# Work on the last two chunks split between the gap of two recurrences and the first 13 steps of the second

### What does this kernel compute?

```python
x = x + gru_like(cond, x)        # recurrence over 256 steps: gates r, z, candidate tanh
x = x + scan_layer(x, cond)      # below
x = x + lstm_like(x, c0=cond, h0=cond)   # recurrence over 256 steps: f, o, g
x = x + experts(x, cond)         # shared network + 2 of 4 experts, GELU

def scan_layer(x, h0):
    f, i = sigmoid(x @ Wf.T + bf), sigmoid(x @ Wi.T + bi)
    s = f + i + EPS
    f, i = f / s, i / s
    info = i * (x @ Wh.T + bh)
    log_f = cumsum(log(f + EPS), axis=1)
    padded = concatenate([0, log_f])
    scaling = exp(log_f[:, -1:] - padded[:, :-1])   # product of the decays from here to the end
    return cumsum(scaling * info, axis=1) + exp(log_f) * h0
```

### What was edited?

The last chunk gets a decay tile and a suffix tile of its own (`decay_last`, `suffix_last`). VectorE rounds the last chunk's x before it normalises the chunk before. In the gap it computes, of the last two chunks, only what enters the factors of the first chunk: the two suffix scans, the chunk product and the scan over the chunks; the norms of the last chunk are made for the forget gate alone, and `later_f` for the first chunk alone. The factors of the other chunks are computed after the first eight steps' x_parts. The initial values of the second recurrence's cell move from behind the first x_parts to places between the suffix scan, the norms and the guarded copy. The other 13 operations of the last two chunks go one into each of steps 0 to 12 of the second recurrence, between the scan that makes the cell state (`cells`) and the operation that makes the hidden state (`hh_`). The addition of the last decays is one of them and leaves step 13. ScalarE waits for `last_info` only before the gates that overwrite `c_c`, and loads the next table of functions after its last guarded copy, no longer before it.

```diff
--- the scalar engine
             guarded(decay_m[:, :, 1:]).then_inc(last_decay, 1)
-            act.wait_ge(last_info, 1)
             for n in range(3 * K):
                 act.wait_ge(last_psum, n + 1)
+                if L1_ORDER[n][0] == 2:
+                    act.wait_ge(last_info, 1)
                 gate1(n, P1_LAST).then_inc(last_gates, 1)
+            act.wait_ge(last_norm, 2)
+            guarded(decay_last[:, :, 1:]).then_inc(last_decay, 1)
             nc.scalar.preload_act_table(ACT.Gelu_apprx_tanh)
-            act.wait_ge(last_norm, 2)
-            guarded(decay_m[:, :, 1:]).then_inc(last_decay, 1)
--- the vector engine, between the recurrences
-            def last_tail(n, t):
-                then_wait(kept_carry())
-                dve.wait_ge(last_decay, n)
-                suffix_scan()
-                decay_scan()
-                then_wait(kept_scan())
-
+            dve.wait_ge(x1_hi_ready, T)
+            x1_lo(T - CH).then_inc(x1_ready, 1)
             normal().then_inc(last_norm, 1)
             dve.wait_ge(last_norm, 1)
             dve.wait_ge(last_gates, 1)
             new_info().then_inc(last_info, 1)
-            dve.wait_ge(last_info, 1)
-            dve.wait_ge(x1_hi_ready, T)
-            x1_lo(T - CH).then_inc(x1_ready, 1)
-            last_tail(1, T - 2 * CH)
-            then_wait(chunk_product(T // CH - 1))
-            kept_to_end(T - 2 * CH)
-            add_decay(T - 2 * CH)
-            decay_carry()
+            dve.wait_ge(last_decay, 1)
+            then_wait(suffix_scan())
+            chunk_product(T // CH - 1)
+            for cell, slot, value in ((cell_mul, 0, 0.0), (cell_mul, 3, -1.0), (cell_add, 0, 1.0)):
+                nc.vector.memset(cell[:, :, slot], value)
             n = K * B * (T // CH)
...
-            normal().then_inc(last_norm, 1)
-            dve.wait_ge(last_norm, 2)
-            dve.wait_ge(last_gates, 1 + 3 * K)
-            then_wait(new_info())
-            last_tail(2, T - CH)
-            nc.vector.tensor_tensor(later_f[:, :, 0:T // CH - 1],
-                                    later[:, 1:n + 1].rearrange("p (j c) -> p j c", c=T // CH)[:, :, 1:],
-                                    suffix_at(0)[:, :, 1:2].broadcast_to([P, K * B, T // CH - 1]), ALU.mult)
-            then_wait(kept_to_end(T - CH))
+            normal(slice(0, 1)).then_inc(last_norm, 1)
+            for slot in (1, 2):
+                nc.vector.tensor_scalar(cell_add[:, :, slot], flat(cond[:, :, :]), -1.0, None, ALU.mult)
+            nc.vector.tensor_scalar(halves(hh_), cond[:, :, :], 2.0, None, ALU.mult).then_inc(s_hi_ready, 1)
+            dve.wait_ge(s_hi_ready, 1)
+            nc.vector.scalar_tensor_tensor(halves(hl_), cond[:, :, :], 2.0, halves(hh_), ALU.mult, ALU.subtract)\
+                .then_inc(s_lo_ready, 1)
+            dve.wait_ge(last_decay, 2)
+            then_wait(suffix_scan(decay_last, suffix_last))
+
+            def later_factors(a, z):
+
+                return nc.vector.tensor_tensor(later_f[:, :, a:z],
+                                               later[:, 1:n + 1].rearrange("p (j c) -> p j c", c=T // CH)[:, :, a + 1:z + 1],
+                                               suffix_at(0, suffix_last)[:, :, 1:2].broadcast_to([P, K * B, z - a]), ALU.mult)
+
+            then_wait(later_factors(0, 1))
+
+            def last_chunks(t):
+
+                if t == 0:
+                    kept_carry()
+                if t == 1:
+                    decay_scan()
+                if t == 2:
+                    kept_scan()
+                if t == 3:
+                    kept_to_end(T - 2 * CH)
+                if t == 4:
+                    add_decay(T - 2 * CH)
+                if t == 5:
+                    decay_carry()
+                if t == 6:
+                    normal(slice(1, 2))
+                if t == 7:
+                    dve.wait_ge(last_gates, 1 + 3 * K)
+                    new_info()
+                if t == 8:
+                    kept_carry()
+                if t == 9:
+                    decay_scan(decay_last)
+                if t == 10:
+                    kept_scan(decay_last)
+                if t == 11:
+                    kept_to_end(T - CH, suffix_last)
+                if t == 12:
+                    add_decay(T - CH)
--- behind the first x_parts (a == 0)
                 if a == 0:
...
+                    then_wait(later_factors(1, T // CH - 1))
--- in step2, between the cell scan and hh_
                 if t > FIRST_UP:
                     hidden_high(t - 1)
+                last_chunks(t)
 
                 dve.wait_ge(c_tanh, t + 1)
--- in the loop of the second recurrence
-                    if t == N_TILES - 3:
-                        add_decay(T - CH)
                     add_hidden((t + 1) * TS, (t + 2) * TS)
```

More of the change, by code:

```diff
@@ L107, in build @@
         suffix = temp(K * B * (CH + 1) + 1)
+        decay_last, suffix_last = temp(K * B * (CH + 1)).rearrange("p (j t) -> p j t", t=CH + 1), temp(K * B * (CH + 1) + 1)
         chunk_f, chunk_one = (temp(K * B * (T // CH)).rearrange("p (j c) -> p j c", c=T // CH) for _ in range(2))
@@ L764, in _ @@
             nc.vector.memset(fma_m, 0.0)
-            for t in (decay_m, decay_a, info, kept, one_first, chunk_f, chunk_one):
+            for t in (decay_m, decay_last, decay_a, info, kept, one_first, chunk_f, chunk_one):
                 ins = nc.vector.memset(t[:, :, :], 0.0)
@@ L769, in _ @@
             nc.vector.memset(chunk_one[:, :, 0], 1.0)
-            nc.vector.memset(suffix[:, K * B * (CH + 1):], 1.0)
+            for t in (suffix, suffix_last):
+                nc.vector.memset(t[:, K * B * (CH + 1):], 1.0)
             nc.vector.memset(hs32, 0.0).then_inc(h_32_ready, 1)
@@ L822, in gate_inverse, with normal @@
                 return nc.vector.reciprocal(sum_c[:, k, :], sum_c[:, k, :])
-            def normal():
-                return nc.vector.tensor_tensor(norm_fi, fi_c, sum_c[:, None, :, :].broadcast_to([P, 2, K, CC]), ALU.mult)
+            def normal(gates=slice(0, 2)):
+                return nc.vector.tensor_tensor(norm_fi[:, gates], fi_c[:, gates],
+                                               sum_c[:, None, :, :].broadcast_to([P, len(range(2)[gates]), K, CC]), ALU.mult)
             by_b = lambda ap: ap.rearrange("p k (t b) -> p k b t", b=B)
@@ L834, in kept_carry, with kept_scan, suffix_scan, kept_to_end @@
                 return nc.vector.tensor_tensor(info[:, :, 1], info[:, :, 1], kept[:, :, CH], ALU.add)
[L836 to L842, removed]
+            def kept_scan(m=decay_m):
+                return nc.vector.tensor_tensor_scan(flat3(kept), flat3(info), flat3(m), 0.0, ALU.add, ALU.mult)
+            def suffix_scan(m=decay_m, to=suffix):
+                return nc.vector.tensor_tensor_scan(to[:, K * B * (CH + 1) - 1::-1], flat3(m)[:, ::-1],
                                                     flat3(one_first)[:, ::-1], 1.0, ALU.mult, ALU.add)
-            suffix_at = lambda n: suffix[:, n:n + K * B * (CH + 1)].rearrange("p (j t) -> p j t", t=CH + 1)
+            suffix_at = lambda n, of=suffix: of[:, n:n + K * B * (CH + 1)].rearrange("p (j t) -> p j t", t=CH + 1)
             def chunk_product(c):
                 return nc.vector.tensor_copy(chunk_f[:, :, bass.ds(c, 1)], suffix_at(0)[:, :, 1:2])
[L850 to L856, removed]
+            def kept_to_end(t, of=suffix):
+                return nc.vector.tensor_tensor(bufU[:, :, bass.ds(t, CH)], kept[:, :, 1:], suffix_at(1, of)[:, :, 1:], ALU.mult)
+            def decay_scan(m=decay_m):
+                return nc.vector.tensor_tensor_scan(flat3(decay), flat3(m), flat3(decay_a), 0.0, ALU.mult, ALU.add)
             def decay_carry():
@@ L967, in _ @@
             new_info().then_inc(last_info, 1)
-            dve.wait_ge(last_info, 1)
-            dve.wait_ge(x1_hi_ready, T)
-            x1_lo(T - CH).then_inc(x1_ready, 1)
-            last_tail(1, T - 2 * CH)
-            then_wait(chunk_product(T // CH - 1))
-            kept_to_end(T - 2 * CH)
-            add_decay(T - 2 * CH)
-            decay_carry()
+            dve.wait_ge(last_decay, 1)
[3 more added lines that the diff above has]
+                nc.vector.memset(cell[:, :, slot], value)
             n = K * B * (T // CH)
             nc.vector.memset(later_f[:, :, T // CH - 1], 1.0)
-            nc.vector.memset(later[:, n:], 1.0)
+            then_wait(nc.vector.memset(later[:, n:], 1.0))
             then_wait(nc.vector.tensor_tensor_scan(later[:, n - 1::-1], flat3(chunk_f)[:, ::-1], flat3(chunk_one)[:, ::-1],
```

### What did one profiled run look like?

One profiled execution on the slowest core, in us unless ns is written; L12 is line 12 of the kernel. 1 busy time (PEld: TensorE's weight loads), 2 busy tenths in 40 slices (PEclk: granted clock), 3 DMA queues, 4 the chain that ended last, 5 costly groups with the idle time before them and its releaser, 6 DMA issues.

```text
span 1199.2 us, 57413 instructions
## 1 busy us (share of the span) xinstructions
PE 1086.1 (91%) x24190; PEld 995.4 (83%) x24190; DVE 966.4 (81%) x5050; ACT 603.2 (50%) x2836; POOL 0.2 (0%) x4
## 2 busy tenths in 40 slices
PE   6888988898898889888459999999999999999996
PEld 6777877787787778777359999999999999999996
DVE  6688888888888888887878888887888887877778
ACT  3444444444444444443336666566656665656574
POOL 0000000000000000000000000000000000000000
PEclk7555555555555555555559999999999999999999
DMA  6010111011011101100000000000000000000002
GB/s 208 16 30 16 30 30 30 16 30 29 16 30 29 30 16 29 30 16 12 23 2 3 4 3 3 3 3 3 3 3 4 3 3 3 3 3 3 3 3 71
DMA packets 10450, 23.88 MB, mean 20 GB/s; under 512 B 1992, under 2 KB 4688, under 8 KB 10192
## 3 DMA queue, kind: packets, MB, share of 16 engines
q1 hardware_dynamic: 9760, 20.14, 5.8%
q10 hardware_dynamic: 432, 0.08, 0.0%
HBM read 18.12 MB, written 2.10 MB: 17 GB/s over the span
## 4 chain that ended last, share of the span: by engine, by line
PE 78%; DVE 13%; ACT 5%; issue 3%; DMA 0%; ACTq 0%; DVEq 0%
PE bank L322 27%; PE bank L512 15%; PE bank L521 14%; PE bank L300 9%; PE bank L482 6%; PE bank L476 6%; DVE hs L811 4%; ACT pre L657 4%; ACT gr L646 1%; DVE rh_hi L928 1%; DVE X L1231 1%; DVE X L1003 1%; PE bank L394 1%; DVE stage L1063 1%; ACT tcell L700 1%
## 5 line engine op out<-in xcount | busy, mean ns | idle before, releaser
L322 PE MATMUL bank<-hs,early 128*128 128x8 f16 x4080 | 186.4, 169 | 54.3 <-DVE hs L811 51.6
L521 PE MATMUL bank<-Sh,early 128*128 128x256 f16 x1136 | 230.4, 273 | 4.9 <-DVE early L1090 4.9
L512 PE MATMUL bank<-early,Sh 128*128 128x128 f16 x2272 | 233.2, 220 | 0.5 <-DVE early L1033 0.5
L322 PEld LDWEIGHTS bank<-hs,early 128*128 128x128 f16 x4080 | 148.6, 105 | 94.4 <-DVE hs L811 89.4
L512 PE MATMUL bank<-early,Sl 128*128 128x128 f16 x1136 | 204.4, 220 | 0.0
L512 PEld LDWEIGHTS bank<-early,Sh 128*128 128x128 f16 x2272 | 182.9, 98 | 1.0 <-DVE early L1033 0.6
L723 ACT ACTIVATE early<-bank,eb1s 128x128 f32<-128x128 f32 x568 | 171.1, 357 | 17.7 <-PE bank L512 12.1
L476 PE MATMUL bank<-h_parts,Sl 128*128 128x8 f16 x3072 | 151.1, 167 | 20.6 <-DVE h_parts L1069 19.3
L476 PEld LDWEIGHTS bank<-h_parts,Sl 128*128 128x128 f16 x3072 | 125.5, 97 | 37.9 <-DVE h_parts L1069 31.6
L521 PE MATMUL bank<-Sl,early 128*128 128x256 f16 x568 | 154.8, 273 | 0.0
L695 ACT ACTIVATE stage<-fg_sum 128x64 f32<-128x64 f32 x256 | 74.3, 290 | 153.1 <-DVE fg_sum L1053 152.1
(11 more groups left out here) (147 smaller groups left out, 2271.5 us busy)
## 6 DMA issues: line engine op xcount, KB each, us to landing
stage<-in_split SPq DMA_DIRECT2D x32, 384.0 KB, 3.2
out<-rows_last SPq DMA_DIRECT2D x16, 128.0 KB, 2.4
X<-in_xT SPq DMA_DIRECT2D x3, 512.0 KB, 12.7
pre<-in_c SPq DMA_DIRECT2D x1, 768.0 KB, 4.5
pre<-in_w SPq DMA_DIRECT2D x1, 768.0 KB, 6.7
pre<-in_u SPq DMA_DIRECT2D x1, 768.0 KB, 7.9
early<-in_eb SPq DMA_DIRECT2D x1, 640.0 KB, 3.8
X<-in_xT SPq DMA_DIRECT2D x1, 384.0 KB, 10.5
```

The costliest lines, as they stand in the source:

```text
L322: last = nc.tensor.matmul(psum[:, m, :], w[:, gate, k, m * P:(m + 1) * P], a[:, k * B:(k + 1) * B], start=False, stop=False, skip_group_ch ...
L512: last = nc.tensor.matmul(out_, w[:, m, cols], x[:, h, k, :], start=k == 0 and n == 0, stop=k == K - 1 and n == 2)
L521: last = nc.tensor.matmul(acc, part[:, t % 3, j, :], w[:, m, f * D:(f + 1) * D], start=f == 0 and n == 0, stop=False, skip_group_check=True)
```

### How long did it take before?

| | |
|---|---|
| time, median of 3 runs | 1201.52 us (1201.46 to 1203.43) |
| the profiled execution's own time | 1200.94 us |
| its span in the profile | 1199.2 us |
| PE busy | 1086.1 us (91%) |
| PEld busy | 995.4 us (83%) |
| DVE busy | 966.4 us (81%) |
| ACT busy | 603.2 us (50%) |
| stretch 575 to 585 us | PE busy 2.20 of 10.00, DVE 9.13, ACT 3.27, granted clock 0.50 |
| stretch 595 to 605 us | PE busy 4.49 of 10.00, DVE 8.50, ACT 3.35, granted clock 0.50 |
| stretch 625 to 630 us | PE busy 4.78 of 5.00, DVE 3.35, ACT 2.97, granted clock 0.69 |
| stretch 630 to 635 us | PE busy 4.79 of 5.00, DVE 3.90, ACT 3.23, granted clock 1.00 |

### Faster or slower?

The edit hardly moved the run time (-0.38%).

The changed kernel takes 1197.69 us (median of 6, 1197.57 to 1198.29) beside 1202.47 us (1201.45 to 1203.63) for the kernel before in the same comparison; the ratio is 0.9962, 95% interval 0.995 to 0.9974. Its profiled execution took 1197.91 us (span 1196.1 us), that of before 1200.94 us (span 1199.2 us), 3.0 us apart. The runs before lay on two levels, three near 1201.5 and three near 1203.5 us; the medians of this comparison are 4.78 us apart and the lower level is 3.8 us above the changed kernel. A second comparison, on another chip, has 1201.92 and 1198.09 us, 3.83 us apart (ratio 0.9968, interval 0.9956 to 0.9979). No trace was kept of an execution on the upper level.

A forecast was written before the change was run, and what follows sets the result against it. Between the recurrences TensorE idles and VectorE's chain, with ScalarE's guarded copies, ends last and bounds the time. 1201.52 - 1.1 - 1.6 - 0.23 + 0.1 = 1198.7 us, range 1197.5 to 1200.3.

The forecast's parts named there:

- The addition of the last decays: Second recurrence, step 13: this operation leaves the step, where its 0.39 us stood in the open; worth 0.23 us.
- The upstream part: VectorE between the recurrences, first suffix scan to 512-wide scan: 2.01 us shrinks to about 0.75; net gain about 1.1 us.
- The downstream part: VectorE between the recurrences, second set of norms to first weighing: 3.20 us shrinks to about 1.6; net gain 1.6 us.
- The price of the 13 operations: Second recurrence, between cell scan and hidden state: nearly all fit VectorE's 0.30 us idle time a step; 0.1 us allowed.
- strongest counter-case: Second recurrence: each of the 13 operations delays it by its whole record, 4.3 us in all, giving 1202.9 us.
- The possible shift of TensorE's clock: Rise to the higher clock level at about 628 us may shift unlike the work, widening the range by some tenths.

### Why was the prediction right, and which term it lacked?

Main cause. VectorE's chain between the two recurrences became shorter, and TensorE waited for its end: it sat idle for 7.80 us before its first matmul on the first x_parts, and for 5.80 us after, and from the low part of those x_parts to VectorE's first gate sum it is 3.02 us in both. So the gain arrives in full. From the last state of the first recurrence to the first of the second the kernel took 15.40 us before and takes 12.72 us after, 2.68 us less; 2.7 were forecast. In the changed kernel, putting the six operations that finish the second last chunk back into the gap made the gap 1.50 us longer; doing the 512-wide scan three times made it 2.52 us longer, with the steps behind it unchanged (34.91 us for steps 0 to 16, beside 34.90).

The upstream part, taking the other operations of the second last chunk out from between the first suffix scan and the 512-wide scan, was forecast at 1.1 us. The stretch between the first suffix scan and the 512-wide scan went from 2.01 to 0.82 us (1.19), and the suffix scan itself started 0.11 us later after the end of the first recurrence's work, since it waits 0.17 us for ScalarE's guarded copy. That is 1.08.

The downstream part, half the last chunk's norms and one chunk's factors in place of all, was forecast at 1.6 us. From the last norms to the first weighing it went from 3.20 to 1.59 us, 1.61 less. Width on this chain costs its full length: with the norms of both gates and the factors of 31 chunks in place of one put back, the gap was 0.62 us longer. The traces have 0.19 us for the product of 16 columns and 0.68 for that of 496. The Trainium skill, in "VectorE: DVE Perf Modes", section "The TRN2 errata", gives (N + 151) / 0.96 ns for an f32 `tensor_tensor` addition of N columns, by which these two products would take an estimated 0.17 and 0.67 us; the traces agree within 0.02.

The price of the 13 operations that moved into steps 0 to 12 was allowed as 0.1 us and was nothing: steps 0 to 13 took 28.26 us before and 28.25 after. Between the cell scan and the hidden state VectorE waits for ScalarE's tanh, 0.30 us by the records. The slot is in truth 0.38 us wide, because the added operation starts 0.20 us behind the cell scan's start, while that one's record of 0.28 still runs, and the hidden state starts 0.58 us behind it. A 144-wide scan, whose record is 0.43 us long, lets the next operation start after 0.37 and just fits. The forecast's argument was right, and its strongest counter-case (4.3 us, each operation at its whole record) did not come. That it hung on the place is shown by the changed kernel with the same operations ahead of the cell scan: 3.17 us longer in gap and steps together, at 1201.12 us no faster than the kernel before (1200.79 on that chip).

The addition of the last decays was forecast to give 0.23 us by leaving step 13. The step went from 2.55 to 2.33 us, and moving that one operation in the kernel before did the same in its trace (its median fell by 0.22 us, within the measurement's uncertainty).

The possible shift of TensorE's clock was held to widen the range by some tenths. The granted clock rose to 1.00 (2.4 GHz) from 0.50 at 628 us before and between 625 and 626 us after, in each case with TensorE busy all through the 2 us before (2.00 of 2.00). Step 14 began 3.12 us earlier and the clock rose 2.31 us earlier, so against the work it rose 0.81 us later; everything from step 14 to the end took 577.47 and 577.56 us. This allowance was right in size: over all ten traces the rise comes 9.4 to 11.5 us after step 14's hidden state and the rest takes 577.18 to 577.88 us, shortest where the rise comes first (577.18 at 9.4) and longest where it comes late (577.88 at 11.2, 577.84 at 11.5). Two traces of the changed kernel itself, with no edit between them, have it at 10.4 and 9.8. So up to 0.7 us of a single execution's time goes along with where the rise falls.

What the sum lacked. The forecast was 1198.7 us and the kernel took 1197.69, inside the range of 1197.5 to 1200.3 but near its lower end. The forecast fall was 2.8 us, the two traces have 3.0, and the medians 4.78 in the first comparison (1202.47 to 1197.69, three of the six runs before being near 1203.5) and 3.83 in the second (1201.92 to 1198.09). The mechanism was right; that the time lies so near the range's end, and still inside, is in part luck, since the forecast took it for granted that everything outside the gap and the steps stays as it was. The two new tiles, of 144 and 145 words, move those allocated behind them by 289 words, four tiles among them that the first (GRU-like) recurrence uses in every step: rh32, fma_m, fma_ab and hs32. The kernel before with nothing but 289 unused words at that place took 1201.06 us beside 1201.99, 0.93 less, and with one word 1200.75, 1.24 less. The interval of the first just includes no change (0.9982 to 1.0002), that of the second doesn't (0.998 to 0.9999). 2.68, 0.22 and 0.93 make 3.83, but the last of them is from another chip, so the exact fit may be chance. In the traces the first recurrence, whose instructions the change doesn't touch, takes 556.94 to 557.07 us in the seven with the tiles moved by 289 words, and 557.54 and 558.03 in the two with the old places. The 558.03 is from the chip on which the medians are 3.83 apart, where the changed kernel's trace has 557.02, but it is of a rather slow execution (1202.16 us, median 1201.70); the 557.54 is not (1200.94 us). The one trace of the kernel with one unused word, of its slowest execution, has 558.05 and so doesn't support the gain that its times show. So the place of the tiles is the likely source of about 0.9 us, supported by the 289-word kernel's times and trace, and less well shown than the 2.68 and the 0.22.

What stays open. On one chip three variants of the changed kernel ran without the changed kernel itself (six operations put back in the gap, the 13 operations ahead of the cell scan, the 512-wide scan three times), and there this extra microsecond is missing: from the lengths that they add (1.50, 3.17 and 2.52 us) the changed kernel would stand at an estimated 1197.89, 1197.95 and 1197.80 us there, close to the 1197.69 and 1198.09 measured elsewhere, but the kernel before stood at 1200.79 and not near 1202. By that reading it is the kernel before that differs between chips and the one with moved tiles that doesn't; it was not tried directly. Why half the runs before in the first comparison lie 2 us above the others was not found either. Why the old place costs time was not found: the mean length of every operation is the same to 1 or 2 ns, and a step is 2 to 4 ns longer (2.1856 and 2.1873 us against 2.1833 to 2.1837).

### What carries over to other kernels?

Between two phases, ask of each operation whether the first operation of the next phase needs it; compute only that, in its smallest width, and put the rest where the engine waits for another one anyway. The width of such a slot is the distance between the starts of its neighbours less the time until the next operation can issue, and it takes what issues within it, even if the records overlap. Here the slot was 0.38 us, and the same operations a few lines earlier in the same loop cost 3.17 us. When a change allocates new tiles, run the old kernel with only the allocation before the whole gain is booked to the idea.

### What was not expected of the hardware?

With 289 unused words of 4 bytes a partition an otherwise unchanged program was 0.93 us faster by the medians on one chip (1201.99 to 1201.06 us), and with one word 1.24 us (1200.75). Over 256 serial steps of 2.18 us that is some 4 ns a step, worked out from the medians; no single operation's mean length shows it, the one trace with one word doesn't have it, and on another chip it seems to be missing. The Trainium skill, in "SBUF — State Buffer", section "Operand start alignment", says that an f32 operand must start at a multiple of 4 bytes, and that this is about legality, not speed. All places tried here keep to it, and the medians with them differ by 0.9 to 1.2 us.

The start of the first recurrence varies from one execution to the next: its first low part of h came at 14.76 to 16.41 us in ten traces, a spread of 1.65 us, larger than several of the effects above. Distances between operations inside a trace are therefore the better measure of anything below a microsecond, as long as the clock's rise doesn't lie between them.
